# Output products moved between the pairs of turned products, and seven idle products, in two 16-head attentions

### What does this kernel compute?

```python
q = layernorm(x) @ Wq + bq; k = context @ Wk + bk; v = context @ Wv + bv
scores = einsum('bhtd,bhsd->bhts', q, k) * 8 ** -0.5
attn = softmax(scores)              # the first attention masks padded keys
ctx = einsum('bhts,bhsd->bhtd', attn, v)
x = x + tanh(gate) * (ctx @ Wo + bo)
```

### What does the change do?

`through_o(b - 4)`, `turn_back(b - 3)` and `turn_o(b - 2)` move from after both pairs of turned products to between them. After `turn_tops(b + 1)`, batches 0, 1, 2 and 3 get 2, 2, 2 and 1 idle products, written to the bank that the scores of b + 2 write next.

```diff
                 def turned_scores(b):

                     for pair in range(2):
+                        if pair == 1:
+                            if b >= 4:
+                                through_o(b - 4)
+                            if b >= 3:
+                                turn_back(b - 3)
+                            if b >= 2:
+                                turn_o(b - 2)
                         if pair == 0:
                             pe.wait_ge(a_taken, tb + b + 1)
...
                         attn_v(0, 1, bank[7])
-                    if b >= 4:
-                        through_o(b - 4)
-                    if b >= 3:
-                        turn_back(b - 3)
-                    if b >= 2:
-                        turn_o(b - 2)
                     if b == 2 or b < 2 and inst == 1:
                         keep_warm((2, 2, 1)[b], bank[6])
                     if b + 1 < B:
                         turn_tops(b + 1)
+                    if b < 4:
+                        keep_warm((2, 2, 2, 1)[b], bank[score_bank(b + 2, 0)])
                     if b + 2 < B:
                         scores(b + 2)
```

### What did one profiled run look like?

How to read it: one execution, slowest core, us unless ns; L and a number is a source line. 1 busy time by engine, 2 the same in 40 slices (tenths; PEclk the granted TensorE clock), 3 DMA queues, 4 the chain that set the end, 5 groups by cost and what they waited for, 6 DMA issues and landing times.

```text
span 550.5 us, 10063 instructions
## 1 busy us (share of the span) xinstructions
PE 523.2 (95%) x3533; PEld 384.6 (70%) x3533; DVE 367.8 (67%) x700; ACT 352.9 (64%) x695; POOL 269.1 (49%) x251
## 2 busy tenths in 40 slices
PE   8998999999999989998889998999999999999997
PEld 5467767875647877776635555578787888888885
DVE  4899467567626467787675676797286666666665
ACT  3686767565664468888655755667666666666663
POOL 7299674860051000111025888200245888888884
PEclk9999999999999999999999999999999999999999
DMA  8400001710000000000000102000103656666641
GB/s 241 186 3 3 1 35 24 178 45 14 1 0 2 0 1 2 1 2 2 1 0 15 30 15 73 0 2 3 36 15 100 178 167 193 173 174 184 169 129 39
DMA packets 14849, 33.53 MB, mean 61 GB/s; under 512 B 2912, under 2 KB 8432, under 8 KB 14672
## 3 DMA queue, kind: packets, MB, share of 16 engines
q1 hardware_dynamic: 14800, 32.89, 20.9%
HBM read 32.03 MB, written 0.85 MB: 60 GB/s over the span
## 4 chain that ended last, share of the span: by engine, by line
PE 72%; DVE 12%; issue 7%; ACT 6%; POOL 2%; DMA 1%; SPq 0%; ACTq 0%; DVEq 0%; POOLq 0%
PE bank L997 9%; PE bank L998 9%; PE bank L999 9%; PE bank L855 3%; PE bank L701 3%; ACT wa L1603 3%; PE bank L707 3%; PE bank L1393 2%; PE bank L744 2%; PE bank L1267 2%; PE bank L1281 2%; PE bank L1256 2%; PE bank L1224 2%; DVE top_wide L1955 1%; PE bank L835 1%
## 5 line engine op out<-in xcount | busy, mean ns | idle before, releaser
L547 POOL TENSOR_TENSOR h_lo<-wc,h_hi 128x512 fp32r<-128x512 f32 x54 | 70.2, 1303 | 13.8 <-ACT h_hi L1663 13.5
L2193 DVE TENSOR_TENSOR wb<-arena,bank 128x512 f32<-128x512 f32 x64 | 44.0, 688 | 34.3 <-PE bank L999 34.2
L997 PE MATMUL bank<-xn_hi,w_hi 128*128 128x512 f32 x168 | 66.0, 393 | 0.9 <-DVE xn_lo L2204 0.5
L999 PE MATMUL bank<-xn_hi,w_lo 128*128 128x512 f32 x168 | 65.6, 390 | 0.0
L998 PE MATMUL bank<-xn_lo,w_hi 128*128 128x512 f32 x168 | 65.5, 390 | 0.0
L1663 ACT ACTIVATE h_hi<-wc 128x512 fp32r<-128x512 f32 x54 | 34.0, 632 | 37.9 <-DVE wc L2201 28.2
L539 POOL TENSOR_TENSOR w_lo<-ring,w_hi 128x384 fp32r<-128x384 f32 x42 | 42.6, 1016 | 7.4 <-ACT w_hi L1509 7.4
L547 POOL TENSOR_TENSOR h_lo<-arena,h_hi 128x512 fp32r<-128x512 f32 x26 | 33.7, 1296 | 21.2 <-ACT h_hi L1663 21.2
L645 POOL TENSOR_TENSOR x<-x,upd 128x128 f32 x7 | 5.6, 794 | 78.7 <-ACT upd L1519 78.7
L1955 DVE TENSOR_REDUCE top_wide<-bank 128x8 f32<-128x1024 f32 x32 | 37.6, 1217 | 1.3 <-PE bank L803 1.3
L1656 ACT ACTIVATE bank<-bank 128x512 f32<-128x512 f32 x64 | 37.2, 581 | 1.6 <-PE bank L999 1.6
(11 more groups left out here) (375 smaller groups left out, 1374.3 us busy)
## 6 DMA issues: line engine op xcount, KB each, us to landing
arena<-comb_rows SPq DMA_DIRECT2D x64, 256.0 KB, 4.1
ring<-in_experts SPq DMA_DIRECT2D x42, 192.0 KB, 2.4
ring<-in_experts SPq DMA_DIRECT2D x8, 256.0 KB, 3.2
mats<-in_mats SPq DMA_DIRECT2D x1, 1472.0 KB, 10.5
mats<-in_mats SPq DMA_DIRECT2D x1, 832.0 KB, 6.7
mats<-in_mats SPq DMA_DIRECT2D x2, 320.0 KB, 8.3
x<-in_x_t SPq DMA_DIRECT2D x1, 512.0 KB, 4.5
context<-in_ctx_t SPq DMA_DIRECT2D x1, 512.0 KB, 4.9
```

What stands on the lines that cost most here:

```text
L547: nc.gpsimd.tensor_tensor(h_lo[:, v % 3, :], hidden_of(v), h_hi[:, v % 3, :].bitcast(f32), ALU.subtract).then_inc(m_h_lo, 1)
L997: mm(out, w, x_, start=start, stop=False)
L999: return mm(out, w_rest, x_, start=False, stop=stop)
L2193: v.tensor_tensor(wb[:, c, :], pair_w[:, slot, c * HALF:c * HALF + HALF], bank[up][:, :], ALU.mult)\
```

### How fast was the old version?

| | us |
|---|---|
| median of 3 runs (553.42 to 555.39) | 554.67 |
| the profiled execution | 552.33 |
| its span | 550.5 |
| TensorE busy | 523.2 (95%) |
| VectorE busy | 367.8 (67%) |
| ScalarE busy | 352.9 (64%) |
| GpSimd busy | 269.1 (49%) |

### What was expected?

One TensorE-VectorE loop was taken to set the pace in steady batches of both 16-head attentions. Twice 1.2 us (2.4) plus 0.44 for idle products gave +2.8 us; less 0.3 slack, 557.2 us, range 554.6 to 558.8.

### Faster or slower?

Change in run time: +0.77%.

The changed kernel took 557.65 us in the median of 15 executions (556.73 to 562.1). Beside it on the same chips the kernel before took 555.39 us (551.84 to 565.4). The ratio is 1.0077, 95% interval 1.0048 to 1.0106: the change makes the kernel slower, by under one per cent. On 554.67 us that is 558.9 us. With them the mean of all 15 is 558.4 us for either kernel, so the ratio tells what the change costs where the kernel before runs at its usual speed, and not what it does to a mean over all executions.

The account below looks back on a forecast made before the run.

Parts of the forecast that it names:

- the steady batch at +0.17 us: Batches 4 to 6 of each 16-head attention: turned products' start to take_tops goes from 1.97 to 2.14 us, +0.17 each.
- Batch 3 at +0.12 us: Batch 3 of each 16-head attention: claimed to lose about 0.12 us, beside batches 4 to 6.
- The end of each attention at +0.56 us: Batch 7 of each attention: idle products and probs_v follow back to back on the chain, so the full 0.56 us shows.
- The idle products at 0.44 us in one batch: Batch 0 of the second attention: the only batch where idle products were expected to show, 0.44 us ahead of largest.
- The 0.3 us of slack: Taken off the summed +2.8 us, for slack in the norms and the last divisions.
- Warming has nothing to give back: Both attentions: the granted clock was already 1.00, so warming was claimed to gain nothing.

### Why was the prediction wrong?

**The main cause of the measured outcome** (ratio 1.0077; about 5.1 us at full clock) is that full-array products between the two pairs end their overlap. The two pairs of turned products lie on different row groups, that is, on different sets of 32 rows of the array. Back to back, both take 0.62 us; alone, eight products take 0.59 us. With the output products between them, a steady batch pays 0.65 us, of which 0.33 us come back because the division no longer stands ahead of the subtraction of the maxima (take_tops) on VectorE. The interval, from one take_tops to the next, goes from 3.82 to 4.14 us. Eight batches, four in each attention, lose about as much, 2.6 us in all; the ends of the two attentions lose 1.8 us, and two idle products 0.4 us. With one product of 0.11 us alone put between the pairs, TensorE spent 0.71 us more in that batch, and with only the last batch put back in one piece the kernel was about 2 us faster at full clock. "TensorEngine Tiling (Array Packing)" of the Trainium skill, Key Properties, states that tiles work independently, and that a change of the tiling mode drains TensorE; the first agrees with the 0.62 and 0.59 us here, and the second is in line with the 0.09 us below, though no run here separates a drain from other costs of the change.

**The direction, and what carries it**, were foreseen: no overlap when split, the division off the loop, and the loss the larger of the two. But the ratio of 1.0077 puts the time at 558.9 us, just outside the range that ended at 558.8, with +0.77% where +0.46% was predicted. The three executions of the changed kernel at a mean clock of 0.988 carry 0.9 of those 4.3 us, so that the time fell outside the range and not inside it hangs on them. That the terms below were too small does not.

**The step that failed: the steady batch at +0.17 us**, from 2.14 us between the start of the turned products and take_tops. It was 2.29 us and +0.32. Pair 1 started 0.31 us after the start of the last output products (52.41 to 52.72), where a product on the full array follows them after 0.22 us (52.47 to 52.69 before): 0.09 us for the change from the full array to 32 rows, which I had left out. It is no wait for VectorE: in batch 7, where pair 1 has none in the program, the same 0.31 us stand (60.87 to 61.18). And turn_tops, the product that turns the maxima, reached take_tops in 0.37 us, not 0.27 + 0.04: 0.06 us more. Behind products on 32 rows it took 0.33 us, where right behind a full-array product it takes 0.27. Each is small, but the term was a difference of nearly equal sums, 0.65 lost and 0.33 won where I had about 0.56 and 0.39, and it is paid in three batches of each attention.

**Batch 3 at +0.12 us** was +0.31 to +0.33. In the kernel before, turn_tops waited 0.23 us for VectorE there, so part of the loss was expected to hide; in the changed kernel VectorE was done at 44.48 and TensorE came to turn_tops at 45.03. Most of the gap, 0.15 us, is the two small terms above once more.

**The end of each attention at +0.56 us** was +0.92 in the first. 0.75 of it comes from the split in batch 7, shown by putting that batch alone back in one piece: 0.56 of lost overlap, as sized, and 0.19 in the idle products behind it. The other 0.17 us is mostly the idle products of batch 6, which came onto the chain because take_tops is now over before they are. Of the roughly 2 us by which the terms fell short of the 4.9 us read from the traces, this end makes 0.7, the steady batches 0.9 and batch 3 0.4.

**The idle products at 0.44 us in one batch** held: 3.97 for 3.53 us. With them alone the kernel took 0.6 us more at clock 1.00, and the ratio was 0.9995.

**The 0.3 us of slack**, taken off for the norms and the last divisions, did not show. The sum of the traces is 4.9 us, the executions at clock 1.00 differ by about 5.1.

**"Warming has nothing to give back" was wrong.** I read the clock of 1.00 in one profile of the kernel before, and took it as given for the changed one. With the move alone the granted clock fell to 0.50 for the last four batches of the first attention, the interval there to 6.79 us, and the kernel took 564.6 to 568.8 us in three executions and 590.2 us in the fourth, ratio 1.0237. The seven idle products are the only difference to the changed kernel, which held 1.00 there. So the change is one loss with a guard against a larger one. The guard isn't complete: in three of 15 executions the mean clock was 0.988, at about 562 us, and with the idle products and another cut of the turned products the clock was 0.65 for 17 us of the second attention. It bears on the kernel before too. With the idle products alone added to it, all ten executions were at 0.997 or more, and beside them 3 of 13 without were at 0.979 or below. Beside the ten executions of the changed kernel with its last batch put back, all at 0.988 or more, 10 of 14 of the kernel before were at 0.976 or below. Each of these 13 took over 560 us.

**What stays open** is why the clock falls. "TensorE: Matmul & The Clock Gate" of the Trainium skill, Part 1, states that a gate sets the clock by how busy the array has been recently. From 40 to 44 us, where it fell, TensorE was busy for 3.17 us with the move alone, 3.62 in the changed kernel, and 3.11 in the kernel before, which kept its clock in that profile though not in all executions. So busy time as the profile counts it doesn't order the three, and no run here separates the causes.

### What carries over to other kernels?

Small products on different row groups of the array overlap only while they stand next to each other in TensorE's order. Before something is put between them to feed another engine earlier, compare the time of both groups together with that of one alone: if they are nearly the same, the split costs one whole group each time. And a granted clock of 1.00 in the kernel before is no promise for the reordered one: read the clock by stage in several executions, and time idle products and the reordering apart, each alone.

### What did the runs show of the hardware?

Sixteen products on all four row groups took 0.62 us, eight on two row groups 0.59, eight on four 0.38. A full-array product between parts of them cost 0.15 us more than its own 0.11 (0.26 us from 385.30 to 385.56), as much as the 0.09 and 0.06 us found on the two sides of such a change in the changed kernel.

The granted clock took its lower level in the middle of a loop in which TensorE had few gaps (idle for 0.83 of the 4 us in which it fell), and stayed there: about 27 us with the move alone. Seven products with no result of use, 1.5 us of TensorE time in each attention, kept it at 1.00 through that stretch in the changed kernel's profile, and in the kernel before they cost nothing that the ratio shows.
